# Graph network kernel on one core: Relu rows kept in one array, three store buffers, and the relative destinations made last

### Which function is being tuned?

```python
h = jnp.maximum(_layernorm(x, axis=-1), 0.0)
theta = h[dst] - h[src]
w = sigmoid(relu(theta @ W1 + b1) @ W2 + b2)
agg = segment_sum(w * theta, dst)
x = x + agg + indeg * (h @ W4 + b4)
h = jnp.maximum(_layernorm(x, axis=-1), 0.0)
x = x + gcn(h, src, dst, edge_weight)   # two convolutions, each with a layer norm
```

### What was edited?

The Relu rows go into the array `H`, every block to a place of its own (in falling order, because the far destinations lie in the low part of `H` until the checks are done; ScalarE waits for those before block 8), and are stored from there. `tst` and `pw3` get a third buffer each, `stage` and the memory of `rows[3]`. The loads of the destinations are issued behind the stores of block 1 and the Relu rows of block 2 instead of ahead of all stores. The base of the groups is stored and read back at other places of the queue. GpSimd, not VectorE, makes the last block's parts. VectorE makes the relative destinations behind block 12, and SyncE issues their stores ahead of the release of the table. Hardware loops of ScalarE, TensorE and GpSimd are written out.

```diff
         pres = [diff, gated]
-        pw3 = [oh[b][:, :, :].rearrange("p a b -> p (a b)").bitcast(BF16)[:, 0:TB * 3 * F]
-               .rearrange("p (t c) -> p t c", t=TB) for b in range(2)]
-        stage_a = [stage, eqm[:, 0:TB, :]]
+        tst_a = [tst[0], tst[1], stage]
+        pw3 = [home[:, :, :].rearrange("p a b -> p (a b)").bitcast(BF16)[:, 0:TB * 3 * F]
+               .rearrange("p (t c) -> p t c", t=TB) for home in (oh[0], oh[1], rows[3])]
+        H_AT = [slice((NB - 1 - i) * TB, (NB - i) * TB) for i in range(NB)]
         hT_a = [hT, eqm[:, TB:2 * TB, :]]
...
         nodes = [
-            node_sems("a", "own stage_ready tr_done hT_ready p_mm q_mm pw1_made p_made pres_made q_out pool_own pw_made last_pw_made"),
+            node_sems("a", "own stage_ready tr_done hT_ready p_mm q_mm pw1_made p_made pres_made q_out pool_own pw_made"),
         ]
...
         stat, sd, norm, rs = sem("stat"), sem("sd"), sem("norm"), sem("rs")
-        h_stored = [sem("h_stored0"), sem("h_stored1")]
-        p_stored = [sem("p_stored0"), sem("p_stored1")]
-        win_stored = [sem("win_stored0"), sem("win_stored1")]
+        h_stored = sem("h_stored")
+        p_stored = [sem(f"p_stored{b}") for b in range(3)]
+        win_stored = [sem(f"win_stored{b}") for b in range(3)]
...
                 sp.dma_start(X[:, at, :], all_rows(x)[:, at, :]).then_inc(ld_x[part], 16)
-            sp.dma_start(dst_i, two(dst[0:EP])).then_inc(ld_edge, 16)
-            sp.dma_start(nxt_i, two(dst[1:EP + 1])).then_inc(ld_edge, 16)
-            sp.dma_start(tail_i[0:GROWS - 1, :], two(dst[0:EP])[1:GROWS, 0:P]).then_inc(ld_edge, 16)
-            sp.dma_start(tail_i[GROWS - 1:GROWS, :], dst[EP + 1 - P:EP + 1].rearrange("(a e) -> a e", a=1)).then_inc(ld_edge, 16)
-            sp.dma_start(far_i, two(dst[FAR:FAR + FROWS * SP_E])).then_inc(ld_edge, 16)
             for b in range(2):
...
             s = nodes[0]
-            def store_h(i, b):
-                wait_apart(sp, (s["stage_ready"], i + 1))
-                sp.dma_start(rows_of(table0, i)[:, :, F:2 * F], stage_a[b][:, :, :]).then_inc(h_stored[b], 16)
-            def store_window_parts(i, b):
-                wait_apart(sp, (s["pw_made"], i + 3))
-                sp.dma_start(rows_of(pwin_d, i), pw3[b]).then_inc(win_stored[b], 16)
-            def store_pair(j, blocks=2, ahead=2, first=False):
-                for b in range(blocks):
-                    i = 2 * j + b
-                    if b < ahead:
-                        store_h(i + 2, b)
-                    if not (first and b == 0):
-                        store_window_parts(i - 1, 1 - b)
-                    wait_apart(sp, (s["p_made"], i + 1))
-                    sp.dma_start(rows_of(table0, i)[:, :, 0:F], tst[b][:, :, :]).then_inc(p_stored[b], 16)
-            store_h(0, 0)
-            store_h(1, 1)
-            store_pair(0, first=True)
-            store_pair(1)
-            store_pair(2)
-            sp.wait_ge(base_ready, 1)
-            sp.dma_start(base_d.rearrange("(g e) -> g e", e=GPP), basef[:, :]).then_inc(base_stored, 16)
-            sp.dma_start(fits_d.rearrange("(g e) -> g e", e=1), fits[:, :]).then_inc(base_stored, 16)
-            sp.wait_ge(base_stored, 32)
-            sp.dma_start(base_all, base_d.partition_broadcast(P)).then_inc(base_back, 16)
-            sp.dma_start(slack[:, 0:GROWS], fits_d.rearrange("(a g) -> a g", a=1)).then_inc(base_back, 16)
-            store_pair(3)
-            sp.wait_ge(rel_made, 1)
-            sp.dma_start(two(relp_d), relp_all).then_inc(rel_stored, 16)
-            sp.dma_start(two(relr_d), relr_all).then_inc(rel_stored, 16)
-            store_pair(4)
-            store_pair(NB // 2 - 1, ahead=1)
-            store_pair(NB // 2, blocks=1, ahead=0)
-            for b in range(2):
-                sp.wait_ge(h_stored[b], 16 * ((NB + 1 - b) // 2 + 1))
-                sp.wait_ge(p_stored[b], 16 * ((NB + 1 - b) // 2 + 1))
+            uses_of = lambda b: (NB + 2 - b) // 3
+            def load_ends():
+                sp.dma_start(dst_i, two(dst[0:EP])).then_inc(ld_edge, 16)
+                sp.dma_start(nxt_i, two(dst[1:EP + 1])).then_inc(ld_edge, 16)
+                sp.dma_start(tail_i[0:GROWS - 1, :], two(dst[0:EP])[1:GROWS, 0:P]).then_inc(ld_edge, 16)
+                sp.dma_start(tail_i[GROWS - 1:GROWS, :], dst[EP + 1 - P:EP + 1].rearrange("(a e) -> a e", a=1)).then_inc(ld_edge, 16)
+                sp.dma_start(far_i, two(dst[FAR:FAR + FROWS * SP_E])).then_inc(ld_edge, 16)
+            def store_h(i):
+                sp.wait_ge(s["stage_ready"], i + 1)
+                sp.dma_start(rows_of(table0, i)[:, :, F:2 * F], H[:, H_AT[i], :]).then_inc(h_stored, 16)
+            def store_p(i):
+                sp.wait_ge(s["p_made"], i + 1)
+                sp.dma_start(rows_of(table0, i)[:, :, 0:F], tst_a[i % 3][:, :, :]).then_inc(p_stored[i % 3], 16)
+            def store_window_parts(i):
+                sp.wait_ge(s["pw_made"], i + 1)
+                sp.dma_start(rows_of(pwin_d, i), pw3[i % 3]).then_inc(win_stored[i % 3], 16)
+            store_h(0)
+            for i in range(NB):
+                if i:
+                    store_window_parts(i - 1)
+                store_p(i)
+                if i + 1 < NB:
+                    store_h(i + 1)
+                if i == 1:
+                    load_ends()
+                if i == 5:
+                    sp.wait_ge(base_ready, 1)
+                    sp.dma_start(base_d.rearrange("(g e) -> g e", e=GPP), basef[:, :]).then_inc(base_stored, 16)
+                    sp.dma_start(fits_d.rearrange("(g e) -> g e", e=1), fits[:, :]).then_inc(base_stored, 16)
+                if i == 7:
+                    sp.wait_ge(base_stored, 32)
+                    sp.dma_start(base_all, base_d.partition_broadcast(P)).then_inc(base_back, 16)
+                    sp.dma_start(slack[:, 0:GROWS], fits_d.rearrange("(a g) -> a g", a=1)).then_inc(base_back, 16)
+                if i == NB - 1:
+                    sp.wait_ge(rel_made, 1)
+                    sp.dma_start(two(relp_d), relp_all).then_inc(rel_stored, 16)
+                    sp.dma_start(two(relr_d), relr_all).then_inc(rel_stored, 16)
+            sp.wait_ge(h_stored, 16 * NB)
+            for b in range(3):
+                sp.wait_ge(p_stored[b], 16 * uses_of(b))
             sp.sem_inc(tables_ready[0], 1)
-            sp.wait_ge(s["last_pw_made"], 1)
-            sp.dma_start(rows_of(pwin_d, NB - 1), pw3[0]).then_inc(win_stored[0], 16)
-            for b in range(2):
-                sp.wait_ge(win_stored[b], 16 * ((NB + 1 - b) // 2 + 1))
+            store_window_parts(NB - 1)
+            for b in range(3):
+                sp.wait_ge(win_stored[b], 16 * uses_of(b))
             sp.wait_ge(rel_stored, 32)
...
             s = nodes[0]
-            pool.sem_inc(s["pw_made"], 2)
-            def split_pair(j):
-                for b in range(2):
-                    i = 2 * j + b
-                    wait_apart(pool, (s["pres_made"], i + 3), (win_stored[b], 16 * j + 16))
-                    pool.tensor_copy(pw3[b][:, :, F:2 * F], pres[b][:, :, :]).then_inc(s["pool_own"], 1)
-                    wait_apart(pool, (s["pool_own"], i + 1))
-                    pool.tensor_tensor(pw3[b][:, :, 2 * F:3 * F], pres[b][:, :, :], pw3[b][:, :, F:2 * F], ALU.subtract)\
-                        .then_inc(s["pw_made"], 1)
-            with pool.Fori(0, NB // 2) as j:
-                split_pair(j)
+            for i in range(NB):
+                pool.wait_ge(s["pres_made"], i + 3)
+                pool.tensor_copy(pw3[i % 3][:, :, F:2 * F], pres[i % 2][:, :, :]).then_inc(s["pool_own"], 1)
+                pool.wait_ge(s["pool_own"], i + 1)
+                pool.tensor_tensor(pw3[i % 3][:, :, 2 * F:3 * F], pres[i % 2][:, :, :], pw3[i % 3][:, :, F:2 * F], ALU.subtract)\
+                    .then_inc(s["pw_made"], 1)
...
                 pool.wait_ge(tables_ready[0], 1)
+                pool.wait_ge(win_stored[2], 16 * ((NB - 2 + 2) // 3))
                 pool.iota(pair2, pattern=[[-2, P]], base=0, channel_multiplier=1, **small_ok).then_inc(iotas2, 1)
...
-                act.wait_ge(s["tr_done"], i + 1)
-                act.wait_ge(h_stored[b], 16 * j + 16)
                 for t in range(TB):
-                    at = ds(i * TB + t, 1)
-                    done = act.activation(stage_a[b][:, t, :], tile_of(X, i, t), ACT.Relu, bias=nmr[:, at], scale=rstd[:, at])
+                    at = slice(i * TB + t, i * TB + t + 1)
+                    done = act.activation(H[:, H_AT[i], :][:, t, :], X[:, i * TB + t, :], ACT.Relu, bias=nmr[:, at], scale=rstd[:, at])
                 done.then_inc(s["stage_ready"], 1)
...
                 act.wait_ge(s["q_mm"], i + 3)
-                act.activation(blk(Q, i), psQ_a[b], ACT.Copy).then_inc(s["q_out"], 1)
+                act.activation(Q[:, i * TB:(i + 1) * TB, :], psQ_a[b], ACT.Copy).then_inc(s["q_out"], 1)
...
             act.sem_inc(s["tr_done"], 2)
```

(48 more changed lines are left out.)

### What did one profiled run look like?

The page is one execution under the profiler, slowest core; times in us unless marked ns, Lnnn a source line. Parts: engine busy times, 40 slices in busy tenths (PEclk is TensorE's granted clock), DMA queues, the critical chain, the costliest instruction groups (busy, mean ns, idle before and its releaser), DMA issues. The chain is left out here.

```text
span 3438.4 us, 79621 instructions
## 1 busy us (share of the span) xinstructions
PE 2899.5 (84%) x26341; PEld 2821.9 (82%) x26341; DVE 2558.9 (74%) x12749; ACT 1187.5 (35%) x3417; POOL 2371.0 (69%) x2461
## 2 busy tenths in 40 slices
PE   3476778888888888888888888789999999999999
PEld 3366668788888788887878788778999999999998
DVE  4444579999999999999999999889544443444443
ACT  3233445555555555555555555422100000000000
POOL 1477777777777777777777777536577773777774
PEclk7788899999999999999999999979999999999999
DMA  5566667777777777777777777633678777777776
GB/s 146 161 156 163 160 162 201 230 209 228 215 220 224 210 234 209 226 210 223 218 217 225 219 225 216 195 119 138 244 286 302 295 285 271 298 289 281 289 288 227
DMA packets 418836, 766.20 MB, mean 223 GB/s; under 512 B 158241, under 2 KB 296561, under 8 KB 408935
## 3 DMA queue, kind: packets, MB, share of 16 engines
q1 hardware_dynamic: 283052, 479.04, 40.6%
q0 software_dynamic: 104128, 267.61, 27.5%
q10 hardware_dynamic: 31248, 14.48, 1.6%
HBM read 602.46 MB, written 178.24 MB: 227 GB/s over the span
## 5 line engine op out<-in xcount | busy, mean ns | idle before, releaser
L851 POOL DMA_INDIRECT rows<-table,idx x1616 | 1559.2, 965 | 492.3 <-issue 472.8
L874 POOL DMA_INDIRECT V<-table,relr x792 | 768.5, 970 | 398.6 <-issue 226.0
L1234 PE MATMUL psA<-V,oh 128*128 128x131 f32 x3232 | 476.6, 292 | 208.0 <-ACT V L1010 206.3
L1234 PEld LDWEIGHTS psA<-V,oh 128*128 128x128 f32 x3232 | 418.5, 199 | 247.4 <-issue 148.6
L1221 PE MATMUL psE<-rows,neg 128*128 128x128 f32 x3232 | 469.0, 289 | 176.9 <-DMA rows<-table,idx 176.4
L1221 PEld LDWEIGHTS psE<-rows,neg 128*128 128x128 f32 x3232 | 405.5, 197 | 197.0 <-DMA rows<-table,idx 195.9
L1010 ACT ACTIVATE V<-rows,V 128x128 f32<-128x128 f32 x1616 | 516.8, 390 | 13.1
L1657 DVE SCALAR_TENSOR_TENSOR psE<-psE,v_w 128x128 f32<-128x128 f32 x1616 | 418.4, 317 | 65.3 <-PE psE L1221 64.2
L1005 ACT ACTIVATE V<-z,b2col 128x4 f32<-128x4 f32 x404 | 121.7, 301 | 917.5 <-DVE psE L1657 894.3
L1217 PE MATMUL psE<-pwin,ohT 128*128 128x128 bf16 x4848 | 348.4, 223 | 16.1 <-DMA pwin<-pwin_d 16.1
L1647 DVE TENSOR_SCALAR oh<-iota_row,relp 128x128 f32<-128x128 f32 x1616 | 346.2, 300 | 0.0
(11 more groups left out here) (203 smaller groups left out, 5108.3 us busy)
## 6 DMA issues: line engine op xcount, KB each, us to landing
A<-s_d SPq DMA_DIRECT2D x36, 3136.0 KB
H<-s_d SPq DMA_DIRECT2D x35, 3136.0 KB
relr<-relr_d SPq DMA_DIRECT2D x202, 256.0 KB
s_d<-A SPq DMA_DIRECT2D x57, 768.0 KB
s_d<-H SPq DMA_DIRECT2D x57, 768.0 KB
rows<-table,idx POOLq DMA_INDIRECT x1616
pwin<-pwin_d SPq DMA_DIRECT2D x202, 96.0 KB
s_d<-A SPq DMA_DIRECT2D x19, 832.0 KB
```

The lines of the kernel that those rows point to most:

```text
L851: pool.indirect_dma_start(out=rows[u][:, j, :], out_offset=None, in_=tables[0], in_offset=bass.IndirectOffsetOnAxis(ap=idx[b][:, h * KU + ...
L874: pool.indirect_dma_start(out=g_slot[u][:, j, :], out_offset=None, in_=tables[n], in_offset=bass.IndirectOffsetOnAxis(ap=e_src[tile_no % 2 ...
L1234: pe.matmul(psA[b][:, 0:AW], oh[b][:, jj, :], V[b][:, jj, 0:AW], start=(jj == 0), stop=False)
```

### How long did it take before?

| what | value |
|---|---|
| time, median of 3 | 3442.3 us (3441.94 to 3446.15) |
| profiled execution, its own time | 3440.4 us, span 3438.4 us |
| busy in the span | PE 84%, DVE 74%, POOL 69%, ACT 35% |
| opening: products with bias, blocks 1, 2, 3, 4, 5 begin on DVE at | 48.1, 56.3, 61.5, 69.7, 71.6 us |
| blocks 6, 7, 8, 9, 10, 11, 12 | 82.0, 83.9, 101.7, 103.9, 122.3, 124.3, 126.7 us |
| the four instructions of the relative destinations | 94.73 to 102.11 us |
| moved by DMA from 0 to 135 us | 20.19 MB, mean 150 GB/s |

### Did it help?

The kernel now needs 0.62% less time.

With the change the kernel takes 3421.3 us (median of four runs, 3418.5 to 3422.3), before 3443.0: a ratio of 0.9938, interval 0.9922 to 0.9954, or 21.7 us less. The forecast was 3407 us, range 3395 to 3424.

The account below looks back on a forecast made before the run. Bound: the large gather stage, starting at its first gather at 133.14 us, then one gather per 1.25 us. Opening gain 41 us, minus 2.5 for the tail and 2 to 5 for the late store, net about 35: 3407 us, range 3395 to 3424.

Parts of the forecast that it names:

- the 20.6 us wait of block 1: Opening: without its 20.61 us wait for the Relu store, block 1 reaches VectorE at 27.5 us instead of 48.08.
- blocks 1 to 7 run at their old pace: Opening: blocks 1 to 7 take 36 us as before, so block 7 comes at about 63 us.
- blocks 8 to 12 up to 4 us each: Opening: 2 to 4 us each plus some base-broadcast wait, instead of 43 us; block 12 at 86, not 126.67: 41 us.
- The tail: Block 12 to first gather: relative destinations now stand there, so 9 us instead of 6.5, minus 2.5.
- one for one: Gather stage: GpSimd issues one gather per 1.25 us regardless, so an earlier first gather should arrive fully at the end.
- the late store: First groups: relative destinations' store lands later and row buffers hold only two groups ahead; another 2 to 5 us may go.
- the rival that it named: Opening and first groups: mid-queue loads delay blocks 2 to 5's stores, late relative destinations starve groups; 3450 us, slower 0.02.
- the 35 that were forecast: Whole kernel: net gain of about 35 us, after the tail and late-store losses.

### Why was the prediction right in its direction and range, and 14 us too low?

**The main cause.** The larger part of the 21.7 us, 11 to 13 us, comes from the added memory for what waits to be stored: the array for the Relu rows and the third buffers for products and window parts. With every buffer as before and all else of the change kept the kernel took 3434.6 us against 3421.3 with the full change; the kernel before took 3445.5 in the same rounds. The two moves add nothing where the memory is there: with the destination loads put back ahead of all stores and the relative destinations put back between the eighth and ninth block it took 3419.2 us. With the Relu rows alone in two buffers again (and their stores issued a block earlier, as before) it took 3426.4, about 5 us more than the change; the other 5 to 8 us fall to the third buffers, a split that is not clear of noise. The other part of the gain, 8 to 11 us, was there without the memory: block 12 reached VectorE at 98.41 us, where it came at 126.67 before and at 86.13 with the full change. It comes from the rest (the two moves, the order of the queue, the last block's parts on GpSimd, the written-out loops). How it divides was not tried, nor what the memory gives without any of the rest.

**The opening.** The prediction took the 20.6 us wait of block 1 off, let blocks 1 to 7 run at their old pace and gave blocks 8 to 12 up to 4 us each, which put block 12 at 86 us. It came at 86.13, but by luck, since two errors cancelled. Block 7 came at 71.25 and not at 63. Of these 8.3 us, 5.7 were lost at block 5, which came 7.63 us behind block 4 instead of 1.92: the destination loads, now in mid-queue (one issue held SyncE for 11.63 us), kept back the store of the parts of block 1, and VectorE waited 5.61 us for it. With the loads ahead of all stores again that wait was gone and block 5 came 1.93 behind block 4. Another 2.8 were lost at block 7, with the loads at either place: ScalarE now waits for the checks before it makes the Relu rows of block 8, and TensorE turns those before it makes the products of block 7, for which VectorE waited 2.72 us. The prediction left this price of the Relu array out. Blocks 8 to 12 then took 14.9 us and not 23. The tail took more than was forecast: from block 12 to the first gather 10.7 us and not 9. So the first gather came at 96.87 us, where 95 followed from the prediction.

**The step that failed: one for one.** The prediction said that an earlier first gather arrives at the end one for one, less 2 to 5 us for a late store. What reaches the end is much nearer the lead of the 17th gather, the first one that needs a buffer back, than that of the first. With the relative destinations made early again the first gather came 10.5 us later (107.37 against 96.87), the 17th 1 us later (127.70 against 126.65), and the time was 3418.7 against 3421.3. Over all kernels the time goes with the 17th gather (times are medians; the kernel before had 3443.0, 3442.8, 3445.5 and 3442.8 us in the four sets of runs, and the ratio is to the one of the same set):

| kernel | first gather, us | 17th gather, us | time, us | ratio |
|---|---|---|---|---|
| before | 133.14 | 153.49 | 3443.0 | 1 |
| all buffers as before, moves kept | 110.91 | 141.62 | 3434.6 | 0.9970 |
| head of the relative destinations apart, 94 rows by ScalarE's queue | 97.22 | 135.62 | 3428.4 | 0.9959 |
| Relu rows in two buffers | 105.15 | 135.14 | 3426.4 | 0.9956 |
| relative destinations made and stored between the eighth and ninth block | 107.37 | 127.70 | 3418.7 | 0.9929 |
| the change | 96.87 | 126.65 | 3421.3 | 0.9938 |
| both moves undone | 104.29 | 124.82 | 3419.2 | 0.9933 |
| destination loads ahead of all stores | 92.95 | 123.73 | 3416.6 | 0.9920 |
| relative destinations' store in 96 and 6 rows | 100.37 | 120.84 | 3414.2 | 0.9919 |
| the same store in pieces behind the first groups | 97.17 | 117.45 | 3408.6 | 0.9892 |

From first to last row 34.4 us of time go with 36.0 us of the 17th gather; the order of the rows in time is broken only within 3 us. The gathers are those of one execution each, and by these executions' own times it is 31.4 us (3440.4 to 3409.0), so the two go together but not one for one to the microsecond.

**The term that was mis-sized: the late store.** The prediction kept 2 to 5 us for the relative destinations landing later. It measured 9.4: the lead of 36.3 us at the first gather is 26.8 at the 17th. Both halves of the rival that it named did happen: loads in mid-queue held back the stores of early blocks, at 5.7 us, and late relative destinations starved the first groups, at 9.4. The reason is how the store runs, not only where it stands. While only the loads of the destinations (102 rows) were in flight, the DMA engines were busy for 0.37 of 16 engines' time (5.9 engines) at 141 GB/s, and with 128-row stores all of it at 317 GB/s. With the same bytes of relative destinations at the same place cut into 96 and 6 rows, the queue moved 265 GB/s before the first gather, the read-back began 10.4 us earlier and the kernel took 3414.2 us. With 94 of the rows on ScalarE's queue they ran at 36 GB/s beside the gathers and the kernel took 3428.4. With the store in pieces of 8 rows behind the first groups' loads the first 17 gathers ran without a stop and it took 3408.6. The Trainium skill, page DMA: Bandwidth & Descriptors, section Why a DMA increments its semaphore by 16 and not by 1, says that a transfer is spread over the largest number of engines, up to 16, that divides the slowest dimension of both sides. By it 102 rows take 6 engines and 94 take 2. The 5.9 engines measured here for the 102-row loads agree, and the 1.5 for the 94 rows beside other traffic are within it.

**What remains.** From the 17th gather (26.8 us) to the last (24.8) and the end of the span (22.1) another 4.7 us go. The gathers' own mean was 966 ns against 965, some 1.5 us in all. The rest was not tried; single runs of the changed kernel differ by 4 us. So the 13 us between the 35 that were forecast and the 22.1 of the span are about 2 in the tail, 6 in the late store and 5 behind the 17th gather.

### What carries over to other kernels?

When a stage fed by a ring of buffers starts earlier, look at the first refill, not at the first start: what the consumers need besides the ring's data sets it. When blocks wait for stores of earlier blocks and there is idle memory, more places to store from can be worth more than moving transfers about in the queue: here 11 to 13 us against nothing for the two moves on top. And look at the row count of a large transfer between the last step of one stage and the first of the next: cutting 102 rows into 96 and 6 brought the first use 10.4 us forward here, and the median time down by 7.

### What did the hardware show that was not expected?

Loads of 102 partition rows moved 141 GB/s on 5.9 engines' worth of time, while 128-row stores reached 317 GB/s and a stretch with the stores of 96 and 6 rows 265. A transfer of 94 rows on ScalarE's queue moved 36 GB/s beside the gathers, and the first groups' loads on the other queue came later than without it (first one-hots at 127.08 us against 119.30): a queue of its own did not keep this slow store out of the way. SyncE was held for 11.63 us by the issue of one load of a single row (0.5 KB) behind two large loads of 102 rows and a small one of 101, and everything behind it in its program with it; with the loads ahead of all stores the same issue took 9.66 us.
